# Windowed attention after a group norm: scores one half quad ahead, one half-tile copy moved to VectorE, and the bias of V folded into the output bias

### Which function is being tuned?

```python
def _gn(v, G=32, eps=1e-5):          # normalised over groups of 4 channels and the whole image
    ...
x = x + _L0_conv_ref(_gn(x), w_in, b_in, w_out, b_out, pce)   # x: (2, 128, 256, 256) float32

def _L0_conv_ref(x, w_in, b_in, w_out, b_out, pce):           # 8 heads of 32, blocks of 4 x 4 pixels
    proj = xt @ w_in.T + b_in
    ...                               # q: 16 queries of a block; k, v: the 12 x 12 window around it
    scores = jnp.einsum('bhvnqd,bhvnkd->bhvnqk', q, k) * scale + amask
    attn = jax.nn.softmax(scores, axis=-1)
    out = jnp.einsum('bhvnqk,bhvnkd->bhvnqd', attn, v)
    out = out @ w_out.T + b_out
```

### What was edited?

Four things. TensorE makes the first half of the scores of quad J + 1 in step J, where it made the second half of quad J, and the bias sums and GpSimd's `spread_q` move ahead with it; the reciprocals of the second half come at the start of the next step. Of the four half-tile copies of a quad, three stay on ScalarE and one goes to VectorE. The bias of V is no longer added to the weighted V: it is multiplied by the output weights once, at the start, and added to the output bias. With it gone, the output's rounding and its rest are one instruction of 512 elements each, where they were two of 256.

```diff
+            def project_bias():
+                pe.wait_ge(bias_ready, 1)
+                for g in range(HG):
+                    mm = nc.tensor.matmul(th_bank[:, 0:1], w_out[:, g], b_all[:, 2 * HG + g:2 * HG + g + 1],
+                                          start=g == 0, stop=g == HG - 1)
+                mm.then_inc(out_bias_made, 1)
...
             for J in range(STEPS):
                 for side in range(2):
-                    if J < ALL_QUADS and (J, side) != (0, 0):
-                        scores(J, side)
+                    if J + side < ALL_QUADS:
+                        scores(J + side, 1 - side)
...
             def keep_pt_halves(J, pair):
                 act.wait_ge(t_made, at(J * 2 + pair + 1))
-                for parts, place in ((slice(0, HALF), PT_LEFT[pair]), (slice(HALF, PARTS), PT_RIGHT[pair])):
+                sides = ((slice(0, HALF), PT_LEFT[pair]), (slice(HALF, PARTS), PT_RIGHT[pair]))
+                for parts, place in sides[:2 - pair]:
...
                 act.wait_ge(y_made, at(P))
-                for g in range(HG):
-                    ins = nc.scalar.activation(o_parts[:, 0, g], o_bank[:, g * PAIR_TOKENS:(g + 1) * PAIR_TOKENS],
-                                               ACT.Identity, bias=b_all[:, 2 * HG + g:2 * HG + g + 1])
-                ins.then_inc(o_ready, 1)
+                nc.scalar.activation(o_parts[:, 0].rearrange("p g n -> p (g n)"), o_bank[:], ACT.Copy).then_inc(o_ready, 1)
...
             spread_q(0)
+            spread_q(1)
             for J in range(ALL_QUADS):
                 norms(J, 0)
-                if J + 1 < ALL_QUADS:
-                    spread_q(J + 1)
                 norms(J, 1)
                 n = PIECE_AT.get(J + 1, 0)
                 if n >= 2 * PIECES:
                     shift_k(n)
-                for i in range(2, 4):
-                    norms(J, i)
+                if J + 2 < ALL_QUADS:
+                    spread_q(J + 2)
+                norms(J, 2)
+                norms(J, 3)
...
             def add_bias(J, i):
-                if i == 0:
-                    dve.wait_ge(t_made, at(J * 2 - 2))
+                if i % 2 == 0:
+                    dve.wait_ge(t_made, at(J * 2 + i // 2 - 3))
...
-                nc.vector.tensor_copy(places, t_bank[:].rearrange("p (s c) -> p s c", s=2)).then_inc(pt_dve, 1)
+                ins = nc.vector.tensor_copy(places, t_bank[:].rearrange("p (s c) -> p s c", s=2))
+                if pair == 1:
+                    ins = nc.vector.tensor_copy(pt_sb[HALF:PARTS, pt_place(J, PT_RIGHT[pair])].rearrange("p r h q -> p (r h q)"),
+                                                th_bank[HALF:PARTS, 0:2 * PARTS])
+                ins.then_inc(pt_dve, 1)
...
             def split_o(P):
                 dve.wait_ge(o_ready, at(P + 1))
-                for g in range(HG):
-                    ins = nc.vector.scalar_tensor_tensor(
-                        out=o_parts[:, 1, g], in0=o_bank[:, g * PAIR_TOKENS:(g + 1) * PAIR_TOKENS],
-                        scalar=b_all[:, 2 * HG + g:2 * HG + g + 1], in1=o_parts[:, 0, g],
-                        op0=ALU.add, op1=ALU.subtract)
-                ins.then_inc(o_split, 1)
+                nc.vector.tensor_tensor(o_parts[:, 1].rearrange("p g n -> p (g n)"), o_bank[:],
+                                        o_parts[:, 0].rearrange("p g n -> p (g n)"), ALU.subtract).then_inc(o_split, 1)
...
+                if n == 1:
+                    dve.wait_ge(out_bias_made, 1)
+                    nc.vector.tensor_tensor(b_out[:], b_out[:], th_bank[:, 0:1], ALU.add).then_inc(out_bias_ready, 1)
...
             for J in range(STEPS):
-                n = PIECE_AT.get(J + 1)
                 live = J < ALL_QUADS
+                if 0 <= J - 1 < ALL_QUADS:
+                    invert(J - 1, 2)
+                    invert(J - 1, 3)
                 if J % 2 == 1 and J >= 5:
                     residual((J - 5) // 2)
-                if live and J > 0:
-                    add_bias(J, 0)
-                    add_bias(J, 1)
+                if live:
+                    add_bias(J, 2)
+                    add_bias(J, 3)
                 if J % 2 == 0 and J >= 4:
                     split_o(J // 2 - 2)
+                if 0 <= J - 1 < ALL_QUADS:
+                    keep_pt(J - 1, 0)
                 if live:
                     invert(J, 0)
-                if 0 <= J - 1 < ALL_QUADS:
-                    keep_pt(J - 1, 0)
-                if live:
                     invert(J, 1)
                 if J in PIECE_AT:
                     keep_v(PIECE_AT[J])
-                if live:
-                    add_bias(J, 2)
-                    add_bias(J, 3)
-                    invert(J, 2)
+                if J + 1 < ALL_QUADS:
+                    add_bias(J + 1, 0)
+                    add_bias(J + 1, 1)
                 if 0 <= J - 1 < ALL_QUADS:
                     keep_pt(J - 1, 1)
-                if live:
-                    invert(J, 3)
-                if n is not None:
-                    round_x(n)
-                    split_x(n)
+                if J + 1 in PIECE_AT:
+                    round_x(PIECE_AT[J + 1])
+                    split_x(PIECE_AT[J + 1])
```

More of the change, by code:

```diff
@@ L156, in build @@
         mean_ready, mean_seen, bias_ready = sem("mean_ready"), sem("mean_seen"), sem("bias_ready")
+        out_bias_made, out_bias_ready = sem("out_bias_made"), sem("out_bias_ready")
         cleared_pool = sem("cleared_pool")
@@ L411, in transposes @@
                 pe.wait_ge(pt_act, at(J * 2 + pair))
+                pe.wait_ge(out_bias_ready, 1)
                 for bank, place, cb in ((t_bank, 0, 0), (th_bank, 0, TILE_CB), (t_bank, 1, 2 * TILE_CB)):
@@ L463, in _ @@
                 project_q(n)
+                if n == 0:
+                    project_bias()
                 project_v(n)
@@ L552, in _ @@
             for n in range(AHEAD):
-                if n == EARLY:
-                    exps(0, 0)
-                    exps(0, 1)
                 keep_k(n)
@@ L561, in _ @@
                 for i in range(4):
-                    if J < ALL_QUADS and (J > 0 or i > 1):
+                    if J < ALL_QUADS:
                         exps(J, i)
@@ L791, in _ @@
             for J in range(STEPS):
-                n = PIECE_AT.get(J + 1)
                 live = J < ALL_QUADS
+                if 0 <= J - 1 < ALL_QUADS:
+                    invert(J - 1, 2)
+                    invert(J - 1, 3)
                 if J % 2 == 1 and J >= 5:
                     residual((J - 5) // 2)
-                if live and J > 0:
-                    add_bias(J, 0)
-                    add_bias(J, 1)
+                if live:
+                    add_bias(J, 2)
+                    add_bias(J, 3)
                 if J % 2 == 0 and J >= 4:
                     split_o(J // 2 - 2)
-                if live:
-                    invert(J, 0)
                 if 0 <= J - 1 < ALL_QUADS:
@@ L806, in _ @@
                 if live:
+                    invert(J, 0)
                     invert(J, 1)
```

### Where does the old version spend its time?

The page is one execution under the profiler, slowest core; times in us unless marked ns, Lnnn a source line. Parts: engine busy times, 40 slices in busy tenths (PEclk is TensorE's granted clock), DMA queues, the critical chain, the costliest instruction groups (busy, mean ns, idle before and its releaser), DMA issues.

```text
span 927.5 us, 43312 instructions; the slowest of 8 cores (919.8 to 927.5 us)
## 1 busy us (share of the span) xinstructions
PE 743.6 (80%) x16596; PEld 596.5 (64%) x16596; DVE 745.9 (80%) x3367; ACT 765.0 (82%) x2978; POOL 640.2 (69%) x1706
## 2 busy tenths in 40 slices
PE   0000279999899999999989899999999999999986
PEld 0000267877777777777767677777777777777764
DVE  5688958888788888888878788888888888888874
ACT  0000049999999999999989999999999999999995
POOL 5150026667787887788867788888888877878873
PEclk9999999999999999999999999999999999999999
DMA  8999934224133222323241323232323123222101
GB/s 239 322 334 331 323 91 123 54 66 150 45 93 90 66 77 73 118 49 94 49 131 43 88 51 119 69 94 52 103 85 94 49 87 93 49 52 72 25 15 47
DMA packets 44589, 97.45 MB, mean 105 GB/s; under 512 B 10208, under 2 KB 29152, under 8 KB 41312
## 3 DMA queue, kind: packets, MB, share of 16 engines
q1 hardware_dynamic: 42528, 94.54, 34.2%
q10 hardware_dynamic: 1856, 0.15, 0.1%
HBM read 52.18 MB, written 8.39 MB: 65 GB/s over the span
## 4 chain that ended last, share of the span: by engine, by line
ACT 70%; PE 12%; issue 9%; DMA 3%; POOL 2%; ACTq 2%; DVE 1%; DVEq 0%; POOLq 0%
ACT probs L529 38%; ACT pt_sb L536 16%; ACT q_all L518 6%; ACT k_all L506 5%; ACT o_parts L546 5%; PE s_bank L398 3%; PE o_bank L443 2%; ACTq L487 2%; PE t_bank L415 2%; PE kq_bank L348 2%; DMA bias_raw<-pce_d 2%; POOL bias_all L600 1%; DVE probs L741 1%; PE y_bank L455 1%; PE v_bank L373 1%
## 5 line engine op out<-in xcount | busy, mean ns | idle before, releaser
L639 POOL TENSOR_SCALAR probs<-probs,inv_sum 128x144 f32<-128x144 f32 x1024 | 389.7, 397 | 176.8 <-DVE inv_sum L750 169.3
L529 ACT ACTIVATE probs<-probs,minus_max 128x144 f32<-128x144 f32 x1024 | 411.8, 408 | 20.1 <-DVE minus_max L741 18.2
L741 DVE CUSTOM_DVE_ANT_0 probs<-s_bank,bias_all 128x144 f32<-128x144 f32 x1024 | 253.1, 303 | 46.8 <-PE s_bank L398 36.3
L415 PE MATMUL t_bank<-ident,probs 128*128 128x128 f32 x1024 | 204.1, 281 | 56.4 <-ACT pt_sb L536 51.4
L536 ACT ACTIVATE pt_sb<-th_bank 64x256 f32<-64x256 f32 x512 | 192.2, 375 | 6.9 <-PE t_bank L415 2.4
L529 ACT ACTIVATION_READ_ACCUMULATOR probs<-probs,minus_max 128x1 f32 x1024 | 196.7, 192 | 0.0
L415 PEld LDWEIGHTS t_bank<-ident,probs 128*128 128x128 f32 x1024 | 115.9, 141 | 123.3 <-POOL probs L639 103.7
L398 PE MATMUL s_bank<-k_all,q_diag 64*32 64x144 f32 x8192 | 187.4, 289 | 8.7 <-issue 5.2
L628 POOL TENSOR_TENSOR q_diag<-q_all,head_mask 128x128 f32<-128x128 f32 x512 | 188.4, 399 | 7.0 <-ACT q_all L518 7.0
L757 DVE COPY pt_sb<-t_bank 128x512 f32<-128x512 f32 x256 | 171.7, 671 | 1.6 <-PE t_bank L415 1.6
L750 DVE RECIPROCAL inv_sum<-row_sum 128x2 f32<-128x2 f32 x512 | 83.4, 163 | 78.6 <-ACT probs L529 69.9
(11 more groups left out here) (54 smaller groups left out, 648.8 us busy)
## 6 DMA issues: line engine op xcount, KB each, us to landing
k_all<-x_image_d SPq DMA_DIRECT2D x64, 512.0 KB, 11.2
v_all<-v_stage SPq DMA_DIRECT2D x288, 64.0 KB, 2.1
v_all<-v_all SPq DMA_DIRECT2D x98, 128.0 KB, 2.4
x_band<-x_d SPq DMA_DIRECT2D x9, 1024.0 KB, 6.4
y_strip<-x_own_d SPq DMA_DIRECT2D x8, 1024.0 KB, 6.4
out_d<-y_strip SPq DMA_DIRECT2D x7, 1024.0 KB, 4.8
v_all<-v_all SPq DMA_DIRECT2D x14, 160.0 KB, 2.7
out_d<-y_strip SPq DMA_DIRECT2D x1, 768.0 KB, 4.4
```

Source lines behind the costliest of these rows:

```text
L415: mm = nc.tensor.transpose(keys_first[:, place, r], probs[:, J % 2, pair, r, cb:cb + TILE_CB].rearrange("p c b k -> p (c b k)"), ident[:])
L529: nc.scalar.activation(w, w, ACT.Exp, bias=minus_max[:, J % 2, n:n + 1], scale=-1.0, accum_out=row_sum[:, J % 2, n:n + 1]).then_inc(exp_do ...
L639: nc.gpsimd.tensor_scalar(w, w, inv_sum[:, J % 2, n:n + 1], 1.0, ALU.mult, ALU.mult).then_inc(normed, 1)
L741: nc.vector.tensor_tensor_reduce(out=window(J % 2, i, r), in0=s_bank[r][:, WIN_KEYS * (i % 2):WIN_KEYS * (i % 2 + 1)].rearrange("p (c k) - ...
```

### How long did it take before?

| | before |
|---|---|
| time, median of 3 runs | 930.97 us (930.46 to 931.63) |
| time of the profiled execution | 930.1 us |
| its span, slowest core | 927.5 us (cores 919.8 to 927.5) |
| ScalarE (ACT) busy | 765.0 us, 82% |
| VectorE (DVE) busy | 745.9 us, 80% |
| TensorE (PE) busy | 743.6 us, 80% |
| GpSimd (POOL) busy | 640.2 us, 69% |
| share of ACT in the chain that ended last | 70% |
| granted TensorE clock, mean of each core | 0.992 to 0.999 |

### What happened to the run time?

Change in run time: -5.4%.

| | before | after |
|---|---|---|
| time, median | 931.0 us (930.46 to 931.63) | 879.8 us (876.7 to 885.5) |
| ratio, 95% interval | | 0.946 (0.941 to 0.951) |
| time of the profiled execution | 930.1 us | 881.3 us |
| its span, slowest core | 927.5 us | 879.5 us |
| quads 16 to 112, mean of eight cores | 575.7 us, 6.00 each | 536.2 us, 5.59 each |

The last line is the time between the first bias sums of these two quads in each core's trace. Executions in which the cores of one die took longer at a lower granted clock (one of the kernel before, 966.2 us at 0.87, is such) are left out of every time and ratio in this document.

A forecast was written before the change was run, and what follows sets the result against it. ScalarE was taken to bound the kernel at 6.04 us a quad; with three engines close, 5.7 was expected, 0.33 us times 128 or 42 us less, start and end under 2 us: 889 us, range 872 to 908.

The forecast's parts named there:

- Step 1: Where the change acts, ScalarE bounds the kernel, busy 192 to 196 us of every 200 in the steady stretches.
- Step 2: Off ScalarE: one half-tile copy, 0.39 us, and the merged output activation, 0.10 us; together 0.49 us a quad.
- Step 3: Earlier scores lift waits for maxima and for scaled probabilities; only the former, 6.4 us in 400, lay on ScalarE.
- Step 4: ScalarE, TensorE and VectorE stand at 5.3 to 5.55 us; 5.7 us a quad taken, gaining 42 us, not 63.
- Step 5: VectorE gains a 256-element copy, about 0.40 us; merged subtraction returns about 0.10; from 5.0 to 5.3 us a quad.
- The strongest risk: In-order VectorE, 95% loaded, delivers bias sums or reciprocals late; ScalarE waits over 0.6 us a quad; 945 us; slower 0.04.
- Start and end: Kernel's start and end change by under 2 us: two exponential groups come later, two small matmuls are new.

### Why was the prediction right, and which step was wrong?

The kernel went from 931.0 to 879.8 us, inside the forecast 872 to 908 and 9 us faster than the forecast 889. The direction and the size held; one step about what brings the gain did not. That the sum came out in spite of it is partly luck: it takes its gain from ScalarE's relief and asks nothing of the order, so for the relief alone it would have forecast a gain too, where the measurement is a loss.

**The main cause.** It takes both halves of the change together. ScalarE was the limit, busy 387.9 us of 400 in the steady stretch, and the change takes work off it; but that work comes off the time only in the new order, with scores, bias sums and maxima half a quad earlier and the reciprocals of the second half in the next step. With the work moved and the order left as it was, the kernel took 947.5 us, 2% slower than before. With the order changed and the work left in place it took 918.0. The two effects would add to a loss (+18 and -12 us); together they gave -51. With the order and the folded bias of V, and the copy still on ScalarE, it took 901.7: so the order brings 12 us, the bias another 16, and the copy 23, each on top of the one before.

**Step 1: ScalarE bounds the quads of the kernel before. Right.** It is busy 387.9 us of 400 there, and 394 in the two kernels that have the new order and keep the copy on ScalarE; the chain that ended last went from ScalarE 70% to ScalarE 0% with the whole change.

**Step 2: 0.49 us a quad off ScalarE. Right, slightly low.** The forecast took 0.39 us for one half-tile copy and 0.10 for the merged output activation. In the traces two copies took 0.79 us to the next start and one took 0.26 in the place shown, and the output went from 0.73 to 0.50 us per two quads (forecast 0.52). The mean of one copy is 375 ns in both. Over the whole trace ScalarE's busy time fell by 74.7 us, that is 0.58 us a quad, where the forecast took off 0.49. The floor of 5.45 us a quad that the forecast gave does not follow from its own terms: 6.04 less 0.49 is 5.55, and less the idle time too (12.1 us of 400, 0.18 a quad; the forecast said about 10) it is 5.37. With TensorE and VectorE both lightened the quad took 5.34, with ScalarE busy 394.4 us of 400.

The Trainium skill, "ScalarE: Activation LUTs", section "What ACT_TABLE_LOAD costs", gives an activation 186 ns plus 0.833 ns per element with immediate operands, and about 93 ns more with a bias read through a pointer. The trace agrees within 6%: the copies of 256 elements without a bias take 375 ns (an estimate by the page's figures is 399), the output copy of 512 takes 598 (estimate 612), and 256 elements with a bias pointer take 471 (estimate 493). So dropping the bias of V saved the pointer's 96 ns twice per two quads, besides one start of an activation.

**Step 3: the earlier scores only lift waits, of which those for the maxima, 6.4 us in 400, lay on ScalarE; the 0.49 us come off without them. Wrong; this is the step that failed.** For the order alone the size is right: 6.4 us in 400 is 12 us over 128 quads, and the order alone gave 12. But the step read the waits of the kernel before as if they would stay when ScalarE got faster. With the work moved in the old order those waits grew from 6.4 to 47.3 us in 400. A run with the copy done by no engine at all, in the old order, still took 921.5 us: the whole relief of ScalarE gave 9 us. In that kernel's chain the bound is a loop through the engines: ScalarE's copies, transposes, `weigh_v` (in the other quad a projection and the output projection), scores, bias sums, exponentials and copies again. The two kinds of turn take 5.70 and 6.20 us, 5.95 in the mean, and the quad takes 5.97. So before the change ScalarE, at 6.0 us a quad, must have stood just in front of that loop and hidden it; this is inferred, as the chain of the kernel before runs along ScalarE there. In the new order the maxima are there before ScalarE asks for them, and its idle time before exponentials fell from 7.3 to 0.9 us in 400.

**Step 4: three engines stand close, so the whole 63 us cannot be had. Right, and 5.7 us a quad was 0.11 too high.** Over quads 16 to 112 the kernel went from 6.00 to 5.59 us. TensorE is busy 198 us of 200 and forms the chain. The step had TensorE's floor at 5.55 from its busy share; without VectorE's copy it runs its list without a gap in 10.73 us for two quads, 5.37 a quad, so the busy share of the kernel before counted more than the list needs.

**Step 5: VectorE pays 0.40 us a quad for the copy, off the path. The price was right (0.43), the place was not quite.** Leaving the copy out of the changed kernel gave 858.1 us: of the 55 us of work that the copy is, 22 show in the time. They reach it mainly through one wait: VectorE splits the normalised input behind the copy, and TensorE's projection of K stands still 0.20 us for it, of the 0.32 us per two quads by which TensorE's round is longer with the copy. Leaving one of three products out of the projections on TensorE instead gave only 6 us (872.9), all of it in the first 16 quads, for the steady cycle stayed at 11.06 us per two quads: TensorE and VectorE hold it together. With both lightened it took 846.8.

**The strongest risk: VectorE late in the new order, 945 us. It did not come**, but it is what happens in the old order, at 947.5 us: VectorE's list is in order, and there the copy stands between one quad's reciprocals and the next quad's maxima, for which ScalarE waits. Without the copy that kernel takes 27 us less, so about half of the copy's 55 us shows.

**Start and end: 2.2 us more**, where under 2 were forecast: the first bias sums come 1.4 us later in the mean of the eight cores, and the stretch behind the last ones is 0.8 us longer.

What stays open: how much of the 12 us of the order alone comes from the earlier scores, and how much from the reciprocals' new place; no run separates them. Placing `split_x` ahead of the moved copy, which the wait of 0.20 us suggests, was not tried.

### What carries over to other kernels?

When one engine is busy 97% of a stretch, the small waits beside it do not show what holds the kernel once that engine gets faster. Follow, step by step, the loop from a buffer's release back to its release (here 5.95 us in the mean of its two kinds of turn, against 6.0 a quad for the busy engine) before work is moved, and lengthen the lead of the producer first: the same move cost 18 us in the old order and gained 39 in the new one. When work goes to another in-order engine, look at what stands behind it in that engine's list, for that is who pays.

### What did the runs show of the hardware that was not expected?

The same instruction of VectorE changes its length with the moment at which it starts beside GpSimd. `round_x` (128x256, `TENSOR_SCALAR`) took 387 ns in the mean of 430 to 830 us with the whole change, and 574 in the kernel that leaves one of three products out of the projections. In both it starts inside GpSimd's four multiplications for `q_diag`. With the whole change:

```profile
501.54 1.71 POOL L635 TENSOR_TENSOR q_diag<-q_all,head_mask 128x128 f32<-128x128 f32 x4
...
502.10 0.35 DVE L724 TENSOR_SCALAR xh_parts<-x_band,norm 128x256 fp32r<-128x256 f32 x1
```

With fewer products:

```profile
508.18 1.71 POOL L636 TENSOR_TENSOR q_diag<-q_all,head_mask 128x128 f32<-128x128 f32 x4
508.51 0.58 DVE L725 TENSOR_SCALAR xh_parts<-x_band,norm 128x256 fp32r<-128x256 f32 x1
```

GpSimd's four take 1.71 us in both, and 1.48 in the quads between, where no `round_x` falls into them. What differs is the moment: the four start about 0.36 us apart, so `round_x` begins 0.20 us into the second of them with the whole change and 0.33 us into the first with fewer products. The longer one costs 0.2 us per two quads, on the chain of that kernel: part of what the lighter TensorE would have given. The Trainium skill, "SBUF — State Buffer", section "Who interferes with whom", says that GpSimd and a VectorE instruction such as `tensor_scalar`, where it uses both ports, take a shared port pair in turns, and the later one waits. The lengths on both engines agree with that; no run here takes the two engines apart.

Granted clock: core 0 of the profiled execution has 0.55 from 145 to 148 us, so most of that stretch was at 1.2 GHz instead of 2.4. Just before, TensorE had stood still for 2.99 us, and the profile names nothing that it waited for ("issue"). First the scores after the stop in the timeline, then busy times by stretch as in the table after the change, with the granted clock of 0.55:

```profile
145.79 1.21 PE L399 MATMUL s_bank<-k_all,q_diag 64*32 64x144 f32 x29 [2.99 <-issue]
...
145.00:148.00 3.00, 2.21 (x34) 1.72 (x35) 0.81 (x7) 0.06 (x1) 0.96 (x3) 0.55 0.51 165
```

Core 0 reached quad 16 108.9 us after its first bias sums, core 1 after 104.9. Core 5, with a granted clock of 0.90 from 130 to 145 us and no such stop, took 106.1; core 7, with 0.92 there and a stop of 2.72 us, took 108.9. By these four cores, an estimate: about 3 of the 4 us go with the stop and 1 with the clock. What the stop is stays open. With TensorE on the chain such a stop goes straight into the time, which may be why the changed kernel's times spread over 8.8 us where the four of before beside it spread over 1.2. That link was not tested, and the seven of before beside the last three runs spread over 5.5.
